# Layer-0 mixture in three split layers with weights taken in shares, and expert rows stored to token order

## The edit

In the soft mixture the third layer is split as well: `h2` and `Wo` in high and low parts, three fp32r products in place of one fp32 product, with one more pass of ACT and one of DVE for each half of a step; `h1`'s low part has one buffer in place of two. The weights of all three layers come in 24 shares of one expert and one layer; four are split before the first step, the others between the steps of the first chunk, and TensorE waits for each share there. The sorted rows get a 257th column, the number of the row of `y` where the result belongs; they are initialised by one DMA from an input with a number for each empty slot. Dispatch scatters all first choices, waits, adds 4096 to the numbers and scatters all second choices. The expert stage reads the numbers and stores its rows by two indirect scatters for each tile from GpSimd's queue, and combine loads `y` with 16 plain DMAs. In the scan two constants of the schedule of ScalarE's table operations differ.

```diff
--- before.py
+++ after.py
...
-    DT_AT, DELTA_AT, PRODUCT_AT, TURN_AT, XP_AT, BT_AT, TAB_AT, TAB_SPAN = 1, 5, 8, 10, (3, 6), 12, 3, 25
+    DT_AT, DELTA_AT, PRODUCT_AT, TURN_AT, XP_AT, BT_AT, TAB_AT, TAB_SPAN = 1, 5, 8, 10, (3, 6), 12, 0, 28
...
-    GROUP = 2
-    PIECES = [(k, slice(e, e + GROUP)) for e in range(0, NE, GROUP) for k in range(2)]
+    LAYERS = 3
+    RAWS = 2
+    SHARES = [range(LAYERS * (e + 1) + 1, min(LAYERS * (e + 2) + 1, LAYERS * NE)) for e in range(NE)]
...
-        raw = sb("raw", [P, 2, GROUP, CB, C])
-        w12 = [sb(f"w{k + 1}", [P, 2, NE, CB, C], F32R) for k in range(2)]
-        wo = sb("wo", [P, NE, CB, C])
+        raw = sb("raw", [P, RAWS, CB, C])
+        w = [sb(f"w{k + 1}", [P, 2, NE, CB, C], F32R) for k in range(LAYERS)]
...
-        ROWS = 2
-        zero = sb("zero", [P, ROWS * C])
         tns = sb("tns", [P, 2, CB, TK], F32R)
         h1f = sb("h1f", [P, CB, TK])
-        h1 = sb("h1", [P, 2, 2, CB, TK], F32R)
-        h2 = sb("h2", [P, 2, CB, TK])
+        h1 = sb("h1", [P, 2, CB, TK], F32R)
+        h1lo = sb("h1lo", [P, CB, TK], F32R)
+        h2 = sb("h2", [P, 2, CB, TK], F32R)
+        h2lo = sb("h2lo", [P, CB, TK], F32R)
+        h2f = tn[:, :, 0:TK]
...
-            for n, (k, part) in enumerate(PIECES):
-                if n >= 2:
-                    sp.wait_ge(s_wlo, n - 1)
-                sp.dma_start(raw[:, n % 2], (w1_d, w2_d)[k][:, part]).then_inc(s_raw[n % 2], 16)
-            sp.dma_start(wo[:], wo_d).then_inc(s_wo, 16)
-            sp.wait_ge(s_zero, 1)
-            parts = cleared_d.rearrange("(n p k) c -> n p (k c)", p=P, k=ROWS)
-            for n in range(parts.shape[0]):
-                sp.dma_start(parts[n], zero[:]).then_inc(s_clear, 16)
-            sp.wait_ge(s_clear, 16 * parts.shape[0])
+            for n in range(LAYERS * NE):
+                if n >= RAWS:
+                    sp.wait_ge(s_wlo, n - RAWS + 1)
+                sp.dma_start(raw[:, n % RAWS], (w1_d, w2_d, wo_d)[n % LAYERS][:, n // LAYERS]).then_inc(s_raw[n % RAWS], 16)
+            sp.dma_start(cleared_d, zeros_d).then_inc(s_clear, 16)
+            sp.wait_ge(s_clear, 16)
             for i in range(CHUNKS):
                 sp.wait_ge(s_acc, 2 * NE * (i + 1) + 2)
                 sp.dma_start(x2_d[i // 2, i % 2 * TK:(i % 2 + 1) * TK].rearrange("(t p) c -> p t c", p=P),
...
+            def split(i, e, layer):
+
+                if isinstance(i, int) and i == 0:
+                    pe.wait_ge(s_wlo, LAYERS * e + layer + 1)
+
             def first(s, i, e):
+                split(i, e, 0)
                 if e == 0:
                     pe.wait_ge(s_tlo, i + 1)
                 for o in range(CB):
                     pe.wait_ge(s_h1, 2 * s + o + 1)
-                    product(ap[:, o, :], 0, e, o, tns).then_inc(s_pa, 1)
-
-            def second(s, e):
+                    product(ap[:, o, :], 0, e, o, tns[:, 0], tns[:, 1]).then_inc(s_pa, 1)
+
+            def second(s, i, e):
+                split(i, e, 1)
                 pe.wait_ge(s_h1lo, 2 * s + 2 + 2)
                 for o in range(CB):
                     pe.wait_ge(s_h2, 2 * s + o + 1)
-                    product(bp[:, o, :], 1, e, o, h1[:, e % 2]).then_inc(s_pb, 1)
-
-            def third(s, e):
-                pe.wait_ge(s_h2, 2 * s + 2 + 2)
+                    product(bp[:, o, :], 1, e, o, h1[:, e % 2], h1lo).then_inc(s_pb, 1)
+
+            def third(s, i, e):
+                split(i, e, 2)
+                pe.wait_ge(s_h2lo, 2 * s + 2 + 2)
                 for q in range(2):
                     pe.wait_ge(s_acc, 2 * s + q + 1)
                     for t in (2 * q, 2 * q + 1):
-                        for k in range(CB):
-                            mm = pe.matmul(yp[:, t, :], h2[:, e % 2, k, t * P:(t + 1) * P], wo[:, e, k, :],
-                                           start=(k == 0), stop=(k == CB - 1))
+                        terms = [(k, a, b) for k in range(CB) for a, b in PAIRS]
+                        for n, (k, a, b) in enumerate(terms):
+                            part = h2lo if a else h2[:, e % 2]
+                            mm = pe.matmul(yp[:, t, :], part[:, k, t * P:(t + 1) * P], w[2][:, b, e, k, :],
+                                           start=(n == 0), stop=(n == len(terms) - 1))
                     mm.then_inc(s_py, 1)
...
-            pe.wait_ge(s_acc0, 1)
-            pe.wait_ge(s_wlo, len(PIECES))
-            pe.wait_ge(s_wo, 16)
             image(0)
             with pe.Fori(1, B - 1) as b:
                 image(b)
             image(B - 1)
...
+
+            def weights_hi(shares):
+                for n in shares:
+                    e, k = divmod(n, LAYERS)
+                    act.wait_ge(s_raw[n % RAWS], 16 * (n // RAWS) + 16)
+                    act.activation(w[k][:, 0, e], raw[:, n % RAWS], ACT.Copy).then_inc(s_whi, 1)
+
             tn_hi(0)
-            for n, (k, part) in enumerate(PIECES):
-                act.wait_ge(s_raw[n % 2], 16 * (n // 2) + 16)
-                act.activation(w12[k][:, 0, part], raw[:, n % 2], ACT.Copy).then_inc(s_whi, 1)
+            weights_hi(range(LAYERS + 1))
             act.wait_ge(s_bn, 5)
...
                 for o in range(CB):
                     col = e * CB + o
                     act.wait_ge(s_pb, 2 * s + o + 1 + 4)
-                    act.activation(h2[:, e % 2, o, :], bp[:, o, :], ACT.Relu, scale=bns[:, 1, col:col + 1],
-                                   bias=bnt[:, 1, col:col + 1]).then_inc(s_h2, 1)
+                    act.wait_ge(s_h2lo, 2 * s + o + 1)
+                    for out in (h2f[:, o, :], h2[:, e % 2, o, :]):
+                        op = act.activation(out, bp[:, o, :], ACT.Relu, scale=bns[:, 1, col:col + 1],
+                                            bias=bnt[:, 1, col:col + 1])
+                    op.then_inc(s_h2, 1)
 
             def image(b):
                 for half in range(2):
@@ -1540,6 +1549,8 @@
                         relu1(s, e)
                         if not isinstance(b, int) or b > 0 or half > 0 or e >= 1:
                             relu2(s - 1, (e - 1) % NE)
+                        if isinstance(i, int) and i == 0 and e + 1 < NE:
+                            weights_hi(SHARES[e])
                         if e == NE - 1 and not (isinstance(b, int) and b == B - 1 and half == 1):
                             tn_hi(i + 1)
...
+            def weights_lo(shares):
+                for n in shares:
+                    e, k = divmod(n, LAYERS)
+                    dve.wait_ge(s_whi, n + 1)
+                    dve.tensor_tensor(w[k][:, 1, e], raw[:, n % RAWS], w[k][:, 0, e], ALU.subtract).then_inc(s_wlo, 1)
+
             tn_lo(0)
-            for n, (k, part) in enumerate(PIECES):
-                dve.wait_ge(s_whi, n + 1)
-                dve.tensor_tensor(w12[k][:, 1, part], raw[:, n % 2], w12[k][:, 0, part], ALU.subtract).then_inc(s_wlo, 1)
+            weights_lo(range(LAYERS + 1))
 
             def h1_lo(s, e):
+                dve.wait_ge(s_pb, 2 * s + 4)
                 for o in range(CB):
                     dve.wait_ge(s_h1, 2 * s + o + 1 + 2)
-                    dve.tensor_tensor(h1[:, e % 2, 1, o, :], h1f[:, o, :], h1[:, e % 2, 0, o, :],
-                                      ALU.subtract).then_inc(s_h1lo, 1)
+                    dve.tensor_tensor(h1lo[:, o, :], h1f[:, o, :], h1[:, e % 2, o, :], ALU.subtract).then_inc(s_h1lo, 1)
+
+            def h2_lo(s, e):
+                dve.wait_ge(s_py, 2 * s + 4)
+                for o in range(CB):
+                    dve.wait_ge(s_h2, 2 * s + o + 1 + 2)
+                    dve.tensor_tensor(h2lo[:, o, :], h2f[:, o, :], h2[:, e % 2, o, :], ALU.subtract).then_inc(s_h2lo, 1)
 
...
                         begun = not isinstance(b, int) or b > 0 or half > 0
                         h1_lo(s, e)
+                        if isinstance(i, int) and i == 0 and e + 1 < NE:
+                            weights_lo(SHARES[e])
...
+                        if begun or e >= 1:
+                            h2_lo(s - 1, (e - 1) % NE)
...
-                    act.activation(tokens[:, i * TB + t, :], x1[:, i * TB + t, :], ACT.Identity,
+                    act.activation(tokens[:, i * TB + t, 0:C], x1[:, i * TB + t, :], ACT.Identity,
...
-            for t in range(TB):
-                for a in range(TOP):
+            for a in range(TOP):
+                pool.wait_ge(s_num, a + 1)
+                for t in range(TB):
                     pool.indirect_dma_start(sorted_d, bass.IndirectOffsetOnAxis(ap=slots[:, a, t:t + 1], axis=0),
                                             tokens[:, t, :], None).then_inc(s_sc, 16)
-            pool.wait_ge(s_sc, 16 * TOP * TB)
+                pool.wait_ge(s_sc, 16 * TB * (a + 1))
...
+            dve.wait_ge(s_rows, 16)
+            dve.tensor_copy(tokens[:, :, C], numbers1[:]).then_inc(s_num, 1)
...
+            dve.wait_ge(s_sc, 16 * TB)
```

(116 more changed lines are left out.)

4 lines of the change are left out of this document (2 added, 2 removed).

## The computation

```python
# layer 0, soft mixture (each expert on every token; w depends on the position alone)
h = relu(bn1(einsum('bfd,edh->bfeh', x, W1) + b1))
h = relu(bn2(einsum('bfeh,ehk->bfek', h, W2) + b2))
y = einsum('bfeh,ehd->bfed', h, Wo) + bo
out = einsum('bfed,fe->bfd', y, w)
...
# layer 1, routed mixture
probs = softmax(flat @ router_w.T)
topk_probs, topk_idx = top_k(probs, 2)
h = silu(flat @ w1[e].T) * (flat @ w3[e].T)
y = h @ w2[e].T
out = sum over the two chosen experts of gate * y
```

## Baseline

| | |
|---|---|
| time, median of 3 (lowest, highest) | 4780.82 us (4780.71, 4780.96) |
| the profiled execution: own time, span | 4783.45 us, 4781.6 us |
| PE, DVE, ACT, POOL busy, share of the span | 87%, 75%, 62%, 64% |
| mean granted TensorE clock, share of 2.4 GHz | 0.944 |
| DMA, mean over the span | 179 GB/s |
| stretch of scan and front | 0 to about 3200 us |
| stretch of the soft mixture | 3307.6 to about 3943 us |
| stretch of routed experts, of combine | about 4190 to 4690 us, 4690 to 4782 us |

### One profiled run, no edit

How to read it: one execution, slowest core, us unless ns; L and a number is a source line. 1 busy time by engine, 2 the same in 40 slices (tenths; PEclk the granted TensorE clock), 3 DMA queues, 4 the chain that set the end, 5 groups by cost and what they waited for, 6 DMA issues and landing times. The chain is left out here.

```text
span 4781.6 us, 77472 instructions
## 1 busy us (share of the span) xinstructions
PE 4145.8 (87%) x29088; PEld 3649.1 (76%) x29088; DVE 3584.3 (75%) x3228; ACT 2970.9 (62%) x4882; POOL 3052.5 (64%) x1453
## 2 busy tenths in 40 slices
PE   8879989999988988998988998857999996099994
PEld 4468878888878888888888888746888876099994
DVE  5769999999999999999999999932333336177773
ACT  5567677677677677677677677543444444076772
POOL 0059999999999999999999999900000000644445
PEclk9989999999999999999999999976999997599996
DMA  3356676666666666776666676642100001355653
GB/s 115 167 201 233 215 236 231 216 230 231 225 228 228 224 226 225 229 236 222 227 228 222 231 235 212 202 176 90 65 10 5 9 10 37 125 214 207 218 215 112
DMA packets 288160, 857.04 MB, mean 179 GB/s; under 512 B 29290, under 2 KB 108018, under 8 KB 278882
## 3 DMA queue, kind: packets, MB, share of 16 engines
q1 hardware_dynamic: 270178, 747.75, 46.5%
q0 software_dynamic: 17664, 105.02, 6.0%
HBM read 766.67 MB, written 85.98 MB: 178 GB/s over the span
## 5 line engine op out<-in xcount | busy, mean ns | idle before, releaser
L948 POOL TENSOR_TENSOR sc_hc<-sc_hst,sc_crow 128x1024 f32<-128x1024 f32 x704 | 1655.6, 2371 | 120.1 <-DVE sc_hst L999 106.3
L999 DVE TENSOR_TENSOR_SCAN sc_hst<-sc_da,sc_ring 128x1024 f32<-128x1024 f32 x704 | 1587.6, 2276 | 99.4 <-ACT sc_ring L851 36.5
L712 PE MATMUL sc_ring<-sc_table,sc_ut 128*128 128x128 f32 x10240 | 1288.7, 281 | 56.1 <-DVE sc_hc L1007 33.2
L712 PEld LDWEIGHTS sc_ring<-sc_table,sc_ut 128*128 128x128 f32 x10240 | 1224.5, 196 | 91.8 <-issue 90.9
L736 PE MATMUL sc_yps<-keep_identity,sc_hc 128*128 128x128 f32 x8192 | 1039.9, 276 | 220.5 <-POOL sc_hc L948 220.5
L736 PEld LDWEIGHTS sc_yps<-keep_identity,sc_hc 128*128 128x128 f32 x8192 | 915.6, 142 | 340.0 <-POOL sc_hc L948 259.2
L851 ACT ACTIVATE sc_da<-sc_dt,sc_nega 128x1024 f32<-128x1024 f32 x704 | 804.7, 1143 | 379.5 <-DVE sc_hst L999 378.6
L941 POOL TENSOR_TENSOR sc_dbx<-sc_dtx,sc_brow 128x1024 f32<-128x1024 f32 x320 | 759.4, 2373 | 260.5 <-DVE sc_dtx L980 260.5
L999 DVE TENSOR_TENSOR_SCAN sc_ring<-sc_ring,sc_dbx 128x1024 f32<-128x1024 f32 x320 | 729.2, 2279 | 48.3 <-POOL sc_dbx L941 44.1
L851 ACT ACTIVATE sc_ring<-sc_dt,sc_nega 128x1024 f32<-128x1024 f32 x320 | 355.7, 1112 | 244.0 <-DVE sc_hst L999 184.8
L1007 DVE TENSOR_TENSOR sc_hc<-sc_ring,sc_crow 128x1024 f32<-128x1024 f32 x320 | 391.9, 1225 | 28.7 <-issue 14.1
(11 more groups left out here) (222 smaller groups left out, 5333.2 us busy)
## 6 DMA issues: line engine op xcount, KB each, us to landing
sc_crow<-scratch_rows SPq DMA_DIRECT2D x1024, 512.0 KB, 4.9
sc_brow<-scratch_rows SPq DMA_DIRECT2D x80, 512.0 KB, 5.2
sc_src<-scratch_xc SPq DMA_DIRECT2D x64, 512.0 KB, 5.6
scratch_sorted<-so_zero SPq DMA_DIRECT2D x40, 256.0 KB, 5.2
mo_xr<-scratch_sorted SPq DMA_DIRECT2D x40, 256.0 KB, 2.8
scratch_y<-mo_yo SPq DMA_DIRECT2D x40, 256.0 KB
scratch_sz<-fr_sz SPq DMA_DIRECT2D x4, 2048.0 KB, 6.6
scratch_xc<-fr_xco SPq DMA_DIRECT2D x4, 2048.0 KB, 7.5
```

Of the source, the lines that this page charges most:

```text
L712: mm = pe.matmul(out[:, t * P:(t + 1) * P], ut[:, g % 2, t, :], table[:, r, t, :], start=True, stop=True)
L948: pool.tensor_tensor(hc[:, U % HCS, :], hst[:, grank(U) % HS, :], crow[:, U % CRING, :], ALU.mult).then_inc(s_hg, 1)
L999: dve.tensor_tensor_scan(ordered(out), ordered(decay), ordered(inputs), 0.0, ALU.mult, ALU.add).then_inc(s_h, 1)
```

## Forecast, written ahead of the run

Stages run one after another and are summed separately, TensorE pacing the soft mixture and VectorE limiting combine; 27 + 8 + 45 + 3 - 7 = 76 us less gives 4705 us, range 4678 to 4736 us.

## Timing with the edit

New time over old: 0.985, so faster.

The changed kernel takes 4709.69 us (median of four runs, 4702.17 to 4712.68), before 4780.82 us: ratio 0.985, 95% interval [0.9838, 0.9862], so 71 us or 1.5% less. The profiled execution of the changed kernel spans 4710.9 us against 4781.6 us.

What follows compares the result with a forecast made beforehand.

Steps and rivals of the forecast that it cites:

- Combine: Combine stage: plain loads of 8.4 MB in about 25 us, then VectorE limits; about 46 us, a gain of 45 us.
- The split third layer: Soft mixture: 24 fp32r products take about 2.85 us, not 3.27; 0.4 us for each of 64 steps, about 27 us.
- The early start: Start of soft mixture: TensorE idled 26.76 us; now four shares come first, ScalarE waits for some; gain only 8 us.
- Given back: Losses: dispatch's wait between scatter halves, 4 us; expert tiles' row-number reads and less even 1028-byte rows, 3 us.
- The rival: Expert stage: scatters delay weight gathers or buffers by 4 us in 40 tiles, 160 us back, 4865 us; slower given 0.04.
- The scan's constants: Scan before the soft mixture: shifted table operations of ScalarE gain 3 us.

Runs made afterwards that it cites:

- routing part alone: Kernel before with only numbered 257-column rows, one initialising DMA, dispatch in two halves, indirect stores of experts' rows and plain combine loads: 4741.93 us, ratio 0.9921.

## Looking back

### Why the prediction was right, and where its terms were off

The main cause of the 71 us is combine: the 64 indirect gathers, issued one after the other on GpSimd, took 80 of its 91 us, and 16 plain loads replace them. With these loads as the only edit (it leaves out the order of the rows, which the loads need to be of use) the kernel took 4731.0 us in place of 4780.1, a ratio of 0.9899 [0.9883, 0.9916], and the stage fell from 91.1 to 44.9 us. The second cause is the soft mixture, 35 us; alone it gave 4745.8 us. The whole routing part alone gave 4741.9 us, and the two savings of 38 and 34 us add to 72 where 71 were measured.

- **Combine, forecast 45 us, measured 46.7.** The size was right, and so was most of the working: plain loads of 8.4 MB, then VectorE as the limit, with first load, last turn and store around it. VectorE is busy for 27.1 of the 44.4 us, without a break from 4680 to 4690 us while the loads run at 348 GB/s. The loads took 26.5 us from the first issue to the last landing, forecast about 25 (the rate given for it, 204 GB/s / 0.56, would make it 23). Before VectorE's first addition lie 6.0 us, behind its last copy 4.5 us for the last store, and its waits in between are 6.8 us. Missing in the forecast was the largest of these, 5.0 us for the first result's store, which SyncE issues behind the loads. The loads are close behind VectorE: ScalarE, which feeds it, waits 1.3 us for them in each of the eight half images but the first, and such a half image comes every 3.0 us, where VectorE needs 3.3 us. Moving the stores to GpSimd's queue took VectorE's wait of 5.0 us to 0.8 us but made the last loads late (ScalarE waited 3.7 us for each of two, not 1.3); in one trace the stage fell by only 1.8 us. The Trainium skill, Perfetto Trace Analysis, section Engine Utilization under Roofline, puts a single core's ceiling at its 16 DMA engines, about 435 GB/s; the trace stays below it in this stage, with 350 GB/s of loads alone and 403 to 432 GB/s in the highest slices.
- **The split third layer, forecast 0.4 us a step, 27 us.** Right: from the second chunk on a step is shorter by 23.9 us / 56 = 0.43 us, and 64 such steps make 27 us, of the soft mixture's 35. 24 fp32r products of 256 columns take 2.87 us (forecast 2.85; the rows given for it make 2.89), 0.12 us each, as in the expert stage; the eight fp32 products before (16 instructions in the trace) took 3.27 us, 0.41 us each. The Trainium skill, FP8 and Floating Point Precision, section TensorE Precision Notes, gives four passes for true fp32. If a pass took the 0.12 us of an fp32r product, a product would take 0.48 us, an estimate; the trace has 0.41.
- **The early start, forecast 8 us.** The mechanism was named, ScalarE waiting for shares of the weights within the first steps, but the 8 us were set without a size for either half; that the net came out near them is luck. The first chunk is 11.5 us shorter in the changed kernel's trace, 3.4 of it by its eight shorter steps and 8.1 by the start; in two other traces of the same soft mixture it is 15 us shorter, which leaves 12 for the start. Both halves are large. TensorE begins 27 us earlier, and a kernel with W1 and W2 in shares but the third layer as before kept all of it (27 us faster, the first chunk 93.0 us in place of 119.9, no stall). With the third layer split and its weights in shares as well, the first chunk gives 15 to 19 us back (without loss it would take 119.9 - 26.9 - 3.4 = 89.6 us; 104.4, 104.8 and 108.4 us were measured). Three shares go through two buffers in each step, and the third can be loaded only when the first has been split. In six steps ScalarE stands 2.9 to 3.1 us before it, with the next step's work behind it: 18.1 us, where the kernel with two shares a step has no such wait. ScalarE's rounds then take 10.5 us (its splits begin at 3342.7, 3353.1 and 3363.6 us), and a step takes 8.7 us later on. Without the wait a round would be 7.5 us, an estimate, and would fit, so the additional passes alone do not explain the loss. TensorE's stops then cost clock on top. Behind one of 4.6 us the granted clock was 0.50 of 2.4 GHz from 3339 to 3345 us, 0.98 in the 9 us before, and 24 products took 5.3 us in place of 2.9. A second fall, to 0.68 from 3361 to 3365 us and 0.79 from there to 3375 us, is in the trace with 108.4 us alone; at full clock these 14 us would be 3.4 us less, an estimate, which is most of the 4 us between the traces. TensorE's stop before it, 1.8 us, is about as long in the other two (1.7 us), so why the clock fell only here is open. My later expectation that shares without the third layer would also give 8 us was wrong: it took the net for the gross. No run separates the third share from the additional passes of ScalarE and VectorE, or tries a third buffer, so the split of the loss is read from the traces and not shown by a run.
- **Given back, forecast 4 us in dispatch and 3 us in the expert tiles.** Dispatch measured 3.5 us, of which GpSimd's idle time of 2.9 us between the halves is the most. The tiles cost nothing (-0.8 us). What was missed, a term that the forecast has at nothing, is the stage's end: combine begins 10.0 us after the last copy of `y` and not 4.0. The last tile's rows leave by two scatters of 0.96 us, the first 1.5 us after that copy begins, and their last bytes have moved 3.2 us later. Then no engine shows work and nothing moves for 5.3 us before SyncE's first load. With the plain store kept and only combine's loads changed, the first load came 0.8 us after the store's last bytes, and the whole end took 3.3 us. What the 5.3 us are is open; a similar 6 us lie behind the last scatter of dispatch before the change as well.
- **The rival, scatters delaying the weight gathers by 4 us a tile, 4865 us.** It did not come: with the routing part alone the expert stage took 528.9 us against 529.6, though GpSimd was busy 323 us of 528 and not 237. In the code the scatter of a tile stands behind the gather that a later tile needs, as the prediction had it.
- **The scan's constants, forecast 3 us faster.** Not resolved: alone they gave 4781.6 us, ratio 1.0004 [0.9994, 1.0014].

The forecast of 4705 us missed by 5 us. Term by term in the two traces, the unforeseen 6.0 us at the end of the experts is the largest error. The next is 5.5 us for the stages before the soft mixture, forecast 3 us shorter and 2.5 us longer in the trace, which is spread between traces. Against them stand 3.8 us that the tiles did not cost, 1.7 us more in combine and 0.5 us in dispatch. So the sum is closer than its terms.

### What to carry to other kernels

A gather or scatter pays for each issue on the engine that issues it. Move it to the stage where that engine has slack behind something slower, and leave plain transfers where nothing else runs; then look at the last one, whose end nothing hides (here 7.2 us from its start to the next stage's first load). Weights taken in shares between the steps of a running pipeline gave the whole of the idle start back here with two shares a step through two buffers. With three shares a step through the same two buffers, each of six steps had a load's 3 us in it, and TensorE's clock fell behind its stops. Before trusting a share of a few us, compare it over several traces: the same first chunk took 104.4 to 108.4 us.

### What the runs showed of the hardware

An indirect DMA of 128 rows of 1 KB occupied GpSimd for 0.95 us with 0.30 us before the next while little else ran, and 1.1 us for the same kind of store in the expert stage, beside the other engines' work. Rows of 1028 bytes instead of 1024 cost nothing visible: their scatters took 0.96 us against 0.97, the loads of a tile landed after 3.0 us against 2.8. One DMA of 10.5 MB (10280 KB) from DRAM to DRAM landed after 35.6 us, about 295 GB/s in each direction, beside the running mixture; in two other kernels it took 34.3 and 40.4 us. Behind the last indirect scatter of a stage 5.3 to 6.7 us passed from its last bytes to the next stage's first load (four places in three traces); behind a last plain store from SyncE it was 0.8 us to a load from SyncE's queue.
